# First attention stages of a fused four-layer block: contiguous context loads with the clip on GpSimd, and grouped value products in the cross attention

### Which function is being tuned?

```python
Q_phi, K_phi = jax.nn.elu(query), jax.nn.elu(key)              # key = value = context
KV = einsum('bnd,bne->bde', K_phi, value)
Z = 1.0 / (einsum('bnd,bd->bn', Q_phi, K_phi.sum(axis=1)) + 1e-6)
x = layer_norm(query + einsum('bnd,bde->bne', Q_phi, KV) * Z[..., None])
...
q = (layer_norm(x) @ Wq + bq).reshape(B, N, H, D)
kv = (context @ Wkv + bkv).reshape(B, M, 2, H, D)
p = softmax(einsum('bqhd,bkhd->bhqk', q, k) / sqrt(D), axis=-1)
x = x + (einsum('bhqk,bkhd->bqhd', p, v).reshape(B, N, C) @ Woc + boc)
```

### What does the change do?

In the linear attention the column of ones goes, so that loaded rows lie without gaps. The clip at zero moves from VectorE to GpSimd, in a form with two operations, and VectorE adds up the 12 tiles of elu in four steps; one product of that sum with a vector of ones gives the sum of the keys. In the cross attention the value products come in four visits of three tiles, the scores two slots later, and the projections in other slots. ScalarE evicts the projected keys to a buffer in SBUF, from which GpSimd makes both 16-bit parts; GpSimd lays the maxima from a copy. The first score, and no longer the first projection, waits for the rows of ones. Declarations of semaphores are left out below.

```diff
+LOWEST = -3.0e38
...
-        cn = [sb(f"cn{r}", [KP, NJ, D + 1]) for r in range(4)]
+        half, quarter = sb("half", [KP, NJ // 2, D]), sb("quarter", [KP, NJ // 4, D])
+        pair_sum = sb("pair_sum", [KP, D])
+        phis = [sb(f"phis{p}", [KP, D]) for p in range(2)]
+        ones = sb("ones", [KP, 1])
...
-                    else:
-                        sp.wait_ge(ones_set, 4)
                     rows = ctx_in[bass.ds(n, 1)].rearrange("o (p j) d -> (o p) j d", j=NJ)
                     for a, b in CN_PARTS:
-                        sp.dma_start(cn[r][a:b, :, 0:D], rows[a:b]).then_inc(ctx_loaded[r], 16)
+                        sp.dma_start(cn[r][a:b, :, :], rows[a:b]).then_inc(ctx_loaded[r], 16)
...
-                for r in range(4):
-                    pool.memset(cn[r][:, :, D:D + 1], 1.0).then_inc(ones_set, 1)
-
-                def step(n, p, live):
-                    pool.wait_ge(turned_copied, 3 * n + 3)
-                    pool.dma_start(ctx_turned[bass.ds(n, 1)].rearrange("o d k -> (o d) k"), ct[p][:, :]
-                                   ).then_inc(ctx_stored[p], 16)
-                sweep(pool, step, 0)
+                pool.memset(ones[:, :], 1.0).then_inc(ones_set, 1)
+
+                def step(n, r, live):
+                    if live(0):
+                        if live(2):
+                            pool.wait_ge(phi_ready, n - 1)
+                        wait_apart(pool, ctx_loaded[r], transfers(n, r, len(CN_PARTS), 4), beat)
+                        pool.tensor_scalar(neg[r % 2][:, :, :], cn[r][:, :, :], 0.0, LOWEST, ALU.min, ALU.max
+                                           ).then_inc(clipped, 1)
+                    if live(1):
+                        q = (r - 1) % 2
+                        pool.wait_ge(turned_copied, 3 * n)
+                        pool.dma_start(ctx_turned[bass.ds(n - 1, 1)].rearrange("o d k -> (o d) k"), ct[q][:, :]
+                                       ).then_inc(ctx_stored[q], 16)
+                sweep(pool, step, 1, buffers=4)
...
                         for j in range(NJ):
-                            last = pe.matmul(kvp[:, p, 0:D + 1], phi[p][:, j, :], cn[(r - 2) % 4][:, j, :],
-                                             start=j == 0, stop=j == NJ - 1)
-                        last.then_inc(kv_done, 1)
+                            pe.matmul(kvp[:, p, 0:D], phi[p][:, j, :], cn[(r - 2) % 4][:, j, :],
+                                      start=j == 0, stop=j == NJ - 1)
+                        pe.wait_ge(phis_ready, n - 1)
+                        pe.matmul(kvp[:, p, D:D + 1], phis[p][:, :], ones[:, :], start=True, stop=True
+                                  ).then_inc(kv_done, 1)
...
-                def clip(n, r, live):
-                    dve.wait_ge(ctx_loaded[r], transfers(n, r, len(CN_PARTS), 4))
-                    if live(2):
-                        dve.wait_ge(phi_ready, n - 1)
-                    dve.tensor_scalar(neg[r % 2][:, :, :], cn[r][:, :, 0:D], 0.0, None, ALU.min
-                                      ).then_inc(clipped, 1)
-
                 def step(n, r, live):
 
                     p = r % 2
-                    if live(0):
-                        clip(n, r, live)
...
+                    if live(1):
+                        q = (r - 1) % 2
+                        dve.wait_ge(phi_ready, n)
+                        dve.tensor_tensor(half[:, :, :], phi[q][:, 0:6, :], phi[q][:, 6:12, :], ALU.add
+                                          ).then_inc(halved, 1)
+                        dve.wait_ge(halved, n)
+                        dve.tensor_tensor(quarter[:, :, :], half[:, 0:3, :], half[:, 3:6, :], ALU.add
+                                          ).then_inc(quartered, 1)
+                        dve.wait_ge(quartered, n)
+                        dve.tensor_tensor(pair_sum[:, :], quarter[:, 0, :], quarter[:, 1, :], ALU.add
+                                          ).then_inc(paired, 1)
+                        dve.wait_ge(paired, n)
+                        dve.tensor_tensor(phis[q][:, :], pair_sum[:, :], quarter[:, 2, :], ALU.add
+                                          ).then_inc(phis_ready, 1)
...
-        e = sb("e", [KP, 4, HQ])
+        e = sb("e", [KP, 2 * GROUP, HQ])
+        kf = sb("kf", [128, 3, 500])
+        topt = sb("topt", [NT, 128])
...
-        K_SLOTS, V_SLOTS = (2, 4, 6), (8, 9, 10)
+        K_SLOTS, V_SLOTS = (2, 3, 5), (6, 8, 9)
+        SCORE_AT = 2
+        WEIGH_AT = {7: (2, 0), 10: (2, 1), 1: (3, 2), 4: (3, 3)}
+        GATHER_AT = 5
...
+                def spread_queries(a, p, live):
+
+                    if live(3):
+                        pool.wait_ge(scored, NJ * (a - 1))
...
+                def split_keys(n, p, k, live):
+
+                    c = slice(500 * k, 500 * k + 500)
+                    if k == 0 and live(2):
+                        pool.wait_ge(stacked[p], transfers(n - 2, p, 12))
+                        pool.wait_ge(piece_max, PIECES * (n - 1))
+                    wait_apart(pool, k_evicted, 3 * n + k + 1, beat)
+                    pool.tensor_scalar(kh[p][:, c], kf[:, k, :], 1.0, 0.0, ALU.mult, ALU.add).then_inc(k_high, 1)
+                    pool.wait_ge(k_high, 3 * n + k + 1)
+                    pool.tensor_tensor(kl[p][:, c], kf[:, k, :], kh[p][:, c], ALU.subtract).then_inc(k_low, 1)
+
+                def lay_shift(a, p, more):
+
+                    if more:
+                        pool.wait_ge(k_low, 3 * a + 6)
+                    pool.wait_ge(top_copied, a + 1)
+                    pool.tensor_tensor(qs[p][96:96 + NT, :].rearrange("p (t c) -> p t c", t=NT),
+                                       topt[:, :].rearrange("p (o c) -> p o c", o=1).to_broadcast([NT, NT, 128]),
+                                       m.mask_tile[:, :].rearrange("p (t o) -> p t o", o=1)
+                                       .to_broadcast([NT, NT, 128]), ALU.mult).then_inc(shift_laid, 1)
+
+                def step(n, p, live):
+                    if live(1):
+                        spread_queries(n - 1, 1 - p, live)
+                    if live(0):
+                        if live(2):
+                            pool.wait_ge(shift_laid, n - 1)
+                            pool.wait_ge(piece_max, PIECES * (n - 1))
+                        pool.tensor_tensor(qh[p][:, :].rearrange("p (h q) -> p h q", h=H),
+                                           m.qh[:, tokens(n)].rearrange("p (o q) -> p o q", o=1)
+                                           .to_broadcast([128, H, NQ]),
+                                           m.mask_head[:, :].rearrange("p (h o) -> p h o", o=1)
+                                           .to_broadcast([128, H, NQ]), ALU.mult).then_inc(qh_spread, 1)
+                        for k in range(3):
+                            split_keys(n, p, k, live)
+                    if live(1):
+                        lay_shift(n - 1, 1 - p, live(0))
+                sweep(pool, step, 1)
 
...
-                pe.wait_ge(ones_set, 2)
...
-                            pe.wait_ge(shift_laid, n - 1)
+                            pe.wait_ge(top_copied, n - 1)
                         elif live(1):
-                            pe.wait_ge(k_low, 3 * n)
+                            pe.wait_ge(k_evicted, 3 * n)
                     else:
-                        pe.wait_ge(k_low, 3 * n + k)
+                        pe.wait_ge(k_evicted, 3 * n + k)
...
                     if j == 0:
+                        if first:
+                            pe.wait_ge(ones_set, 2)
                         pe.wait_ge(stacked[p], transfers(a, p, 12))
...
+                    pe.wait_ge(exped, NJ * a + GROUP * (k + 1))
...
+                    for j in range(GROUP * k, GROUP * (k + 1)):
+                        for g in range(8):
+                            q = 32 * (g % 4)
+                            h, width, c = (3 * g, 3 * NQ, 0) if g < 4 else (8 + g, NQ, 3 * NQ)
+
+                            last = pe.matmul(pvp[q:q + 32, c:c + width], vx[p][:, j, g, :],
+                                             e[:, j % (2 * GROUP), NQ * h:NQ * h + width], start=(j == 0 and g < 4),
+                                             stop=j == NJ - 1, tile_position=(0, q), skip_group_check=True)
+                        last.then_inc(weighed, 1)
...
+                    for s in range(NJ):
+                        if s in WEIGH_AT:
+                            back, k = WEIGH_AT[s]
+                            if live(back):
+                                weigh(n - back, p if back == 2 else 1 - p, k, not live(back + 1))
...
+                        if live(1) and 2 * s < PIECES:
+                            piece(n - 1, 1 - p, 2 * s, not live(2))
+                        if s >= SCORE_AT and live(2):
+                            score(n - 2, p, s - SCORE_AT, not live(3))
+                        if s < SCORE_AT and live(3):
+                            score(n - 3, 1 - p, NJ + s - SCORE_AT, False)
```

(108 more changed lines are left out.)

### Where does the old version spend its time?

How to read it: one execution, slowest core, us unless ns; L and a number is a source line. 1 busy time by engine, 2 the same in 40 slices (tenths; PEclk the granted TensorE clock), 3 DMA queues, 4 the chain that set the end, 5 groups by cost and what they waited for, 6 DMA issues and landing times. The chain is left out here.

```text
span 2417.0 us, 58085 instructions
## 1 busy us (share of the span) xinstructions
PE 1986.4 (82%) x19941; PEld 1285.8 (53%) x19941; DVE 1709.3 (71%) x3300; ACT 1360.2 (56%) x2415; POOL 694.8 (29%) x510
## 2 busy tenths in 40 slices
PE   3778677599999999999887785445988888888888
PEld 3778243266666666666534452222555555555553
DVE  3556496677777777777523326995899999999984
ACT  2544243266666666666533333222888888888862
POOL 0000161111111111111000002331766666666630
PEclk8999798799999999999988897556999999999999
DMA  7888000223323323233009980000111111111100
GB/s 193 228 237 222 5 1 0 77 71 91 91 68 95 84 75 95 79 80 95 20 38 280 270 228 1 0 0 26 42 40 35 38 38 38 38 38 38 38 1 15
DMA packets 108285, 190.36 MB, mean 79 GB/s; under 512 B 19886, under 2 KB 75294, under 8 KB 108222
## 3 DMA queue, kind: packets, MB, share of 16 engines
q1 hardware_dynamic: 103614, 164.95, 25.2%
q0 software_dynamic: 4608, 24.58, 3.1%
HBM read 127.13 MB, written 25.49 MB: 63 GB/s over the span
## 5 line engine op out<-in xcount | busy, mean ns | idle before, releaser
L1217 DVE TENSOR_REDUCE c_part<-c_mxp 128x1 f32<-128x500 f32 x672 | 429.4, 674 | 173.7 <-PE c_mxp L1106 169.3
L1190 ACT ACTIVATE c_e<-c_stp 125x896 f32<-125x896 f32 x384 | 351.9, 917 | 97.1 <-PE c_stp L1118 96.5
L1854 ACT ACTIVATE c_e<-c_sp,alpha 128x750 f32<-128x750 f32 x448 | 392.7, 882 | 23.6 <-PE c_sp L1798 21.4
L1812 PE MATMUL c_tp<-ident_h,c_ph 128*128 128x128 f16 x2688 | 230.5, 223 | 72.7 <-DVE c_pt L1874 70.8
L1812 PEld LDWEIGHTS c_tp<-ident_h,c_ph 128*128 128x128 f16 x2688 | 181.1, 100 | 167.7 <-DVE c_pt L1874 113.5
L1106 PE MATMUL c_mxp<-c_kh,c_qb 128*128 128x500 f16 x672 | 254.2, 380 | 3.1 <-DVE c_part L1217 2.2
L1874 DVE TENSOR_SCALAR c_pt<-c_tp 125x768 bf16<-125x768 f16 x448 | 246.3, 550 | 3.5 <-PE c_tp L1812 2.2
L1768 POOL TENSOR_SCALAR c_ki<-c_clipped 128x500 bf16<-128x500 bf16 x96 | 193.0, 2010 | 150.6 <-DVE c_clipped L1885 138.3
L1060 POOL TENSOR_TENSOR c_qs<-qst,mask_quad_ 96x224 f16<-96x224 f32 (+1 forms) x128 | 67.5, 556 | 578.1 <-PE c_stp L1118 578.1
L1133 PE MATMUL c_pvp<-c_e,c_vx 125*32 125x168 f32 (+1 forms) x6144 | 227.0, 265 | 0.6 <-ACT c_e L1190 0.4
L1918 DVE TENSOR_SCALAR c_ph<-c_e,c_inv 128x1500 f16<-128x1500 f32 x224 | 224.1, 1000 | 4.3
(11 more groups left out here) (267 smaller groups left out, 3452.9 us busy)
## 6 DMA issues: line engine op xcount, KB each, us to landing
c_ct<-ctx_turned SPq DMA_DIRECT2D x64, 750.0 KB
ctx_turned<-l_ct POOLq DMA_DIRECT2D x32, 750.0 KB, 4.7
c_ks<-c_kh SPq DMA_DIRECT2D x256, 93.8 KB
f_ct<-ctx_turned SPq DMA_DIRECT2D x32, 750.0 KB
l_cn<-in_ctx SPq DMA_DIRECT2D x32, 672.0 KB
f_cn<-in_ctx SPq DMA_DIRECT2D x32, 672.0 KB
c_ks<-c_kl SPq DMA_DIRECT2D x128, 93.8 KB
l_cn<-in_ctx SPq DMA_DIRECT2D x32, 78.0 KB
```

The source lines that it names most:

```text
L1190: act.activation(e[:, j % 4, :].rearrange("p (a c) -> p a c", a=2), stp[0:KP, 2 * (j % 2):2 * (j % 2) + 2, 0:448], ACT.Exp, scale=SCALE).t ...
L1217: dve.reduce_max(part[:, s // 3, s % 3:s % 3 + 1], mxp[:, (PIECES * p + s) % 2, 0:500], axis=AX.X).then_inc(piece_max, 1)
L1812: last = pe.transpose(tp[:, h, 128 * k:128 * k + 128], ph[r][:, KP * j:KP * j + 128], m.ident_h[:, :])
L1854: act.activation(e[r][:, HALF * h:HALF * h + HALF].rearrange("p (k c) -> p k c", k=2), sp_[:, 2 * h:2 * h + 2, 0:375], ACT.Exp, scale=m.al ...
```

### How fast was the old version?

| | us |
|---|---|
| median of 3 runs (lowest to highest) | 2426.47 (2419.76 to 2426.48) |
| profiled execution, its own time | 2418.64 |
| span of the profile | 2417.0 |
| PE busy | 1986.4 (82%) |
| DVE busy | 1709.3 (71%) |
| ACT busy | 1360.2 (56%) |
| POOL busy | 694.8 (29%) |

### What happened to the run time?

The kernel now needs 2.4% less time.

The kernel takes 2364.07 us (median of 4; 2363.04 to 2365.04) against 2423.11 us: a ratio of 0.9757 (95% interval 0.9736 to 0.9777). Cut at the first instruction of the cross attention and at the first product of the stage behind it, the two spans (2417.0 and 2361.1 us) differ by 4.5 us before the cross attention (it begins at 431.5 and at 427.1 us), by 48.4 us in it (767.1 and 718.7 us) and by 3.1 us behind it.

A forecast was written before the change was run, and what follows sets the result against it. Loads were taken to bound the linear attention and TensorE the cross attention. Savings of 23 us in the former, 35 and 8 us in the latter gave 2426 - 23 - 35 - 8 = 2360 us, between 2322 and 2405.

The forecast's parts named there:

- 43 us forecast: Cross attention: 35 us saved by fewer switches between products, 8 us by an earlier first projection, longer fill and drain included.
- 25 of 60 us back: Cross attention: at most 60 us goes with fewer switches; 25 us returned because neighbouring projections share a bank and await ScalarE's eviction.
- the 35 us counted: Cross attention: saving from value products in visits of three, which leave 128 of 384 switches, after giving back 25 us.
- the 8 forecast: Cross attention start: first projection no longer waits 14.9 us for the ones; with longer fill and drain, 8 us saved.
- 23 us forecast: Linear attention: contiguous rows make loads cheaper, saving 0.75 us times 31 batches.
- VectorE gives up the clip but gets four adds, and stays below that step: Linear attention: VectorE's work per batch stays under the step of 6.5 us that the loads set.
- which is hidden: Linear attention: GpSimd's clip takes about 3 us for 1,536 elements and does not lengthen the step.
- The price of the loads: Linear attention: at the store's price per megabyte, 17.91 MB of loads take 35.4 instead of 47.8, 14% less for both queues.
- The rival on the slower side: Clip at 4 ns an element makes GpSimd set a 7 us step; cross-attention waits grow: 2443 us; chance of slower 0.07.

### Why was the prediction right, and the step in it that failed?

The forecast was 2360 us (2322 to 2405), the time 2364.07 us. The main cause of the outcome is the cross attention: 48.4 of the 55.9 us between the two profiled spans, and in it the value products in visits of three tiles, worth about 30 us. The sum came out near although one of its terms was wrong, and that is partly luck. Of 66 us forecast, 59.0 came. The linear attention fell 18.5 us short, and that was made up in part by two gains for which the forecast had no term: about 12 us in the cross attention, and 3.1 us in the stages behind it, which no edit touches.

**Cross attention, 43 us forecast, 48.4 us measured.** The forecast took TensorE as the bound, the issue wait ahead of the value products (90.2 us) as the price of switching, two thirds of it as the most to gain, and gave 25 of 60 us back for projections that wait for evictions. That mechanism held. With one tile a visit again (and the buffers and slots that go with it), all else as changed, the kernel took 2392.8 us and its cross attention 750.1 instead of 718.7 us, so visits of three are worth 29 to 32 us, against the 35 us counted. About half of the 58 us that TensorE saves by the timeline came back as waits for evictions (7 to 36 us on the weight loads) and, which the 25 us did not name, for the turned maxima (8.2 to 27.6 us). The Trainium skill, "TensorEngine Tiling (Array Packing)", section "Key Properties", says that changing the tiling mode drains TensorE. The trace is in keeping with it: a visit to the 32-column tiles begins 0.31 us after the product ahead of it, where untiled ones follow in 0.22 us; that the difference is a drain is not shown. The other 17 us of the stage (767.1 to 750.1 us with one tile a visit) are two things. A start that no longer waits for the rows of ones, 7.4 instead of 12.8 us from the stage's first instruction to the first projection, is over 5 us of the 8 forecast: the wait was 14.9 us, but 9.6 us of waiting for the context load had lain under it. The rest, about 12 us, is a step shorter by 0.41 us, for which the forecast had no term.

**Linear attention, 23 us forecast, 4.5 us measured** (by the start of the cross attention). The step that failed is "VectorE gives up the clip but gets four adds, and stays below that step", together with the clip on GpSimd "which is hidden". The clip was cheaper than thought, 1.46 and not 3 us, but it is not hidden. While it runs, VectorE's adds of two operands in SBUF stand still: the first takes 1.93 us in the mean and 0.95 us alone. The adds themselves are 0.95 + 0.56 + 0.29 + 0.29 = 2.09 us a batch, for a clip of 0.96 us given up. So VectorE became the bound, busy 132 of 140 us between 60 and 200 us, at a step of 6.30 us. With the clip back on VectorE the first add took 0.95 us again and the kernel took the same time, 2365.7 us: moving the clip was worth nothing beside these adds. The Trainium skill, "SBUF — State Buffer", section "Who interferes with whom", says that a VectorE instruction with two SBUF inputs contends with a GpSimd instruction that reads SBUF, and that the order of issue decides who blocks. The trace agrees in both orders: the add took 2.19 us when the clip had begun 0.08 us earlier, the clip 2.29 us when the add went ahead. VectorE's sum before, 115.08 / 32 = 3.6 us a batch, less the clip, plus the adds and up to 1.46 us of standing still, makes 3.6 - 0.96 + 2.09 + 1.46 = 6.2 us: that sum, with the times measured after, and not the loads, comes near the 6.30 us.

**The price of the loads** was also wrong in its reason. A loaded megabyte was to cost what a stored one does, a quarter less; it came down by 13%, and a stored one, laid out as before, by 19%, so that a queue's share of the time is no fixed price. (The 0.75 us a batch counted for it had no working: 14% of 6.5 us is 0.9.) With the contiguous rows alone (clip on VectorE, no adds, so that the denominators lack the sum over the keys) the step over the last 28 batches was 6.04 instead of 6.29 us, 0.25 less, and the cross attention began about 9 us earlier than before the change, not 23. What held the loads was a loop of two steps: a load is issued when a batch's products end and is needed two steps later, and it shared the DMA engines with a store of the turned context that mostly went out at the same moment. A load was then used 7.6 us after its issue in the mean. The store held back until the next load had landed brought that to 6.6 us, and the kernel from 2361.9 to 2341.2 us; with the clip on GpSimd, which puts the store there too, and without the adds, a load was used after 5.8 us and the kernel took 2332.2 us, a step of 5.18 us. So the changed linear attention held a further 32 us, more than forecast, which VectorE's adds, lengthened by the clip, took away. It takes the adds and the clip's place together: with the clip on VectorE, leaving the adds out brought only 3.8 us (2365.7 to 2361.9), since there the store goes out with the load.

**The rival on the slower side,** a clip at 4 ns an element, fell with the profile after: 1.46 us for 1,536 elements is 0.95 ns. The 4 ns belonged to another form (16-bit data, one operation, 2010 ns for 500) and did not carry over.

Open: what 9 to 14 us separate the held-back store with the clip on VectorE from the clip on GpSimd, both without adds, of which up to 5 us may be TensorE's granted clock (0.96 and 1.00 from 60 to 200 us); and how much of the 12 us by the shorter step of the cross attention each of the freed bank, the slots and VectorE's relief brought.

### What carries over to other kernels?

Before work moves to GpSimd, list what VectorE does in the same stretch with two operands in SBUF: here the clip and such adds held each other up (0.95 us became 2.19), so that the move cost what it saved. Where loads and stores share the DMA engines and loads have a deadline, look at when they are issued before counting bytes: holding a store back by a few microseconds was worth 13 to 21 us here, contiguous rows by themselves about 9. Group TensorE's tiled products and count their switches, but allow for waits that come next in line: here they took about half of the 58 us saved.

### What did the runs show of the hardware that was not expected?

GpSimd's clip with two scalar operations ran at 0.95 ns an element on 32-bit data (1.46 us for 1,536), and its copy of 500 elements from 32 to 16 bits took 0.61 us, where the one-operation form on 16-bit data takes 2.01 us for 500; which of the form and the type makes the difference was not tried. A load of 750 KB was used 5.8 us after its issue in the mean where the store before it had gone out 3.0 us earlier, and 7.6 us where both mostly went out together (both without the adds). Behind a wait of 2.92 us for a load, TensorE's granted clock was 0.50 and its next 24 key-value products took 4.54 instead of 2.85 us.
